# A four-layer convolution kernel: building the second row of sampling weights one slot earlier, and the distance weights too

## The chip, the cores and the metric

The kernel runs on one core of a Trainium2 chip. A core has five engines that run side by side and wait for each other through semaphores: TensorE (PE in the profile), VectorE (DVE), ScalarE (ACT), GpSimd (POOL) and SyncE (SP), which here only issues transfers. The metric is the time of one launch on the device, in microseconds, as the median of several runs.

## The reference, cut to what matters

The input is 16 images of 128 channels and 56x56 pixels. Four layers follow each other, each with a group normalisation in front and a residual sum behind it: a whitening, a deformable convolution (the stage that the change touches), a windowed attention, and a masked 3x3 convolution. Everything is float32.

```python
x = x + _L0_conv_ref(_gn(x), ...)      # whitening
x = x + _L1_conv_ref(_gn(x), ...)      # deformable convolution, 16 groups of 8 channels, 9 taps
x = x + _L2_conv_ref(_gn(x), ...)      # attention in 7x7 windows
x = x + _L3_conv_ref(_gn(x), ...)      # mask, relu, 3x3 convolution

# inside _L1_conv_ref
offset = x1 @ off_w + off_b
mask = softmax((x1 @ mask_w + mask_b).reshape(N, H, W, G, P), -1)
# for each pixel, group and tap: a bilinear sample at the tap's place plus its offset, times its mask
samp = (v00 * (1 - wx) + v01 * wx) * (1 - wy) + (v10 * (1 - wx) + v11 * wx) * wy
out = einsum('hwpc,hwp->hwc', samp, m)
out = out @ out_w + out_b
```

## The kernel before, in words

Offsets are taken to be below one pixel (a flag leads to a slow general path where they are not; it isn't taken here). Then the nine bilinear samples of a pixel all lie in the 5x5 pixels around it, and the deformable convolution becomes 25 shifted copies of the image, each times a weight of its own for each pixel and group, summed up.

The image is held in 112 tiles (one for each partition) of 7 rows by 4 pixels. A *chunk* c (0 to 6) is one row of every tile. For each chunk the engines do this:

- TensorE projects offsets and mask logits (`project`, L702 and L705), in two halves of two pixels. ScalarE copies each half out (`copy_offsets`, L1219).
- ScalarE turns the offsets of a half into "hats", the three distance weights of a tap (`hats`, L1227 to L1233, five instructions and the read of an accumulator). It does the exponential of the mask (`exp_mask`, L1238).
- VectorE does the rest of the softmax (`shift_mask` L1637 and L1638, `sum_mask` L1644 and L1645, `norm_mask` L1650), multiplies the mask into the hats (`rows_by_mask`, L1657), and builds the 25 weights in three blocks, `by_row(n, c, 0)`, `by_row(n, c, 1)` and `by_row(n, c, 2)`. A block is one multiplication (L1669) and three additions into `kw[c % 2]` (L1675). `kw` has two buffers, which GpSimd clears (L550) once the multiplies of two chunks before are through.
- VectorE multiplies five shifts at a time with their weights (`multiply(n, c, dy)`, L1692, dy 0 to 4) into one of two product buffers, and TensorE sums them in PSUM with ten pairs of matmuls by the identity (`sum_taps(n, c, dy)`, L879 and L881). With two buffers `multiply` can be at most two ahead of `sum_taps`.
- `taps_sum`, `turn_sum`, `turned_sum`, `project_out` and `sampled` (L1247, L889, L1253, L897, L1259) take the sum of chunk c - 1 out during chunk c.

A *slot* c.d below is chunk c with dy = d; a sampling stage has 35 slots, 0.0 to 6.4. Each engine has its own list of instructions, in an order written out by hand in its `sample_tiles`, slot for slot. Into the slots of image i + 1 the rest of image i is woven: `after_windows(i, q)` with q = 2s and 2s + 1, s being the slot's number. On VectorE these are the statistics of the window tokens (slots 0.1 and 0.2, behind a transfer), their softmax (1.2, L1873, which needs TensorE's L924), the sums of the attention output (2.2 to 3.3, L1888, each needing TensorE's L979), the third group normalisation (3.4), the mask of the last layer (4.0 to 4.2: L1901, L1903 to L1925, L1928, L1932) and the sums of the last convolution (from 5.1, L1937). On TensorE they are L913, L924, L969, L979 and the convolution L683.

There are 16 sampling stages. The first, of image 0, has nothing woven in. The other 15 are the second half of a loop pass (`windows(i, i + 1)` and then `sample_tiles(i + 1, i)`).

The waits that matter: `multiply(n, c, dy)` with dy below 3 needs block dy of its chunk (`k_s`); `hats(n, c, ...)` overwrites what the blocks of chunk c - 1 read, and so waits for all three of them (`k_s.at(n, 3 * c)`); `rows_by_mask` needs both halves of the hats (`ht_s`); the first block of a chunk waits for the result of `rows_by_mask`, then tells ScalarE that the logits are read (`rw_s`), and waits until GpSimd has cleared `kw`.

Of the kernel before, what the change touches and what calls it, by code (L numbers as in the profile page):

```python
# [112 lines left out]
def build(nc, a):  # L113
    with ExitStack() as ctx:
# [249 lines left out]
        def alone(eng):  # L364
            eng.sem_inc(s_passed, 1)
# [23 lines left out]
        def offsets_of(c):  # L389
            return (om_later, hat_later) if c else (om_first, hat_first)  # L390
# [666 lines left out]
        def _(act):  # L1057
# [147 lines left out]
            def by_half(v, half):  # L1205
                return v.rearrange("p (q t g) -> p q t g", t=T4, g=G1)[:, :, 2 * half:2 * half + 2, :]

            def hats_of(n, c, half):
                hat = offsets_of(c)[1]
                return [by_half(hat[0:PT, k, :, :].rearrange("p c n -> p (c n)"), half) for k in range(3)]  # L1210

            def copy_offsets(n, c, half):

                act.wait_ge(of_p.sem, of_p.at(n, 2 * c + half + 1))
                if c:
                    act.wait_ge(rw_s.sem, rw_s.at(n, c))
                else:
                    act.wait_ge(y1_g.sem, y1_g.at(n))
                nc.scalar.activation(by_half(offsets_of(c)[0][0:PT, :], half),  # L1219
                                     ps[0:PT, off_bank(c):off_bank(c) + 2, 0:OFFS].rearrange("p t (q g) -> p q t g", g=G1),  # L1220
                                     ACT.Copy).then_inc(of_c.sem, 1)

            def hats(n, c, half):
                h, offs = hats_of(n, c, half), by_half(offsets_of(c)[0][0:PT, 0:2 * HN], half)
                act.wait_ge(of_c.sem, of_c.at(n, 2 * c + half + 1))
                act.wait_ge(k_s.sem, k_s.at(n, 3 * c))
                nc.scalar.activation(h[1], offs, ACT.Abs)  # L1227
                nc.scalar.activation(h[2], offs, ACT.Relu)
                nc.scalar.activation(h[0], offs, ACT.Relu, scale=-1.0).then_inc(of_h.sem, 1)
                act.wait_ge(of_h.sem, of_h.at(n, 2 * c + half + 1))  # L1230
                own.step(nc.scalar.activation(offs, h[1], ACT.Relu, bias=neg1[0:PT, :],
                                              accum_out=near[0:PT, 2 * c + half:2 * c + half + 1]))
                nc.scalar.activation(h[1], h[1], ACT.Copy, scale=-1.0, bias=1.0).then_inc(ht_s.sem, 1)  # L1233
# [6 lines left out]
            def taps_sum(n, c):  # L1240
                act.wait_ge(pr_u.sem, pr_u.at(n, (c + 1) * SHIFTS))
                if c == 0:
                    for u in range(2):
                        act.wait_ge(wf_out[u].sem, wf_out[u].at(n, 0))
                else:
                    act.wait_ge(dc_p.sem, dc_p.at(n, c))
                nc.scalar.activation(total[:, 0, :], ps[:, 3, :], ACT.Copy)  # L1247
                nc.scalar.activation(total[:, 1, :], ps[:, 4, :], ACT.Copy).then_inc(sum_s.sem, 1)

            def turned_sum(n, c):  # L1250
                act.wait_ge(dc_p.sem, dc_p.at(n, c + 1))
                act.wait_ge(oo_p.sem, oo_p.at(n, c))
                nc.scalar.activation(dc.rearrange("c (p t) -> c p t", t=T4),  # L1253
                                     ps[:, 5, 0:T4 * PT].rearrange("c (t p) -> c p t", t=T4), ACT.Copy
                                     ).then_inc(dc_s.sem, 1)
# [57 lines left out]
            def sample_tiles(n, i):  # L1313
                copy_offsets(n, 1, 0)
                for c in range(TR):
                    ahead = c + 1 < TR
                    for dy in range(SHIFTS):
                        s = c * SHIFTS + dy
                        if c and dy == 0:
                            taps_sum(n, c - 1)  # L1320
                        elif c and dy == 1:
                            turned_sum(n, c - 1)
                        elif c and dy == 2:
                            sampled(n, c - 1)
                        if ahead and dy == 0:
                            copy_offsets(n, c + 1, 1)
                        elif ahead and dy == 2:
                            exp_mask(n, c + 1)
                        if i is not None:
                            after_windows(i, 2 * s)  # L1330
                        if ahead and 0 < dy < 3:
                            hats(n, c + 1, dy - 1)
                        elif c + 2 < TR and dy == 4:
                            copy_offsets(n, c + 2, 0)
                        if i is not None:
                            after_windows(i, 2 * s + 1)
# [41 lines left out]
        def _(dve):  # L1378
# [13 lines left out]
            with dve.Fori(0, N // 2) as i:  # L1392
                own.turn(i, DVE_A)
                for u in range(2):
                    n = i * 2 + u
# [234 lines left out]
            def logits_of(c):  # L1630
                return offsets_of(c)[0][0:PT, 2 * HN:]
# [21 lines left out]
            def rows_by_mask(n, c):  # L1653
                logits, hat = logits_of(c), offsets_of(c)[1]
                dve.wait_ge(ht_s.sem, ht_s.at(n, 2 * c + 2))
                ownm.settle()
                ownm.mark(V.tensor_tensor(hat[0:PT, :, 1, :], hat[0:PT, :, 1, :],  # L1657
                                          logits.rearrange("p (a n) -> p a n", a=1).to_broadcast([PT, 3, HN]),
                                          ALU.mult))

            def by_row(n, c, bb):

                tt, hat = terms if c else om_first, offsets_of(c)[1]
                if bb:
                    dve.wait_ge(k_s.sem, k_s.at(n, 3 * c + bb))
                else:
                    ownm.settle()
                    dve.sem_inc(rw_s.sem, 1)
                ownm.step(V.tensor_tensor(tt[0:PT, :].rearrange("p (a n) -> p a n", a=3), hat[0:PT, :, 0, :],  # L1669
                                          hat[0:PT, bb, 1:2, :].to_broadcast([PT, 3, HN]), ALU.mult))  # L1670
                if bb == 0:
                    dve.wait_ge(k_z.sem, k_z.at(n, c + 1))
                for aa in range(3):
                    k5 = kw[c % 2][0:PT, :].rearrange("p (y x n) -> p x y n", y=5, x=5)[:, aa:aa + 3, bb:bb + 3, :]
                    ins = V.tensor_tensor(k5, k5, tt[0:PT, aa * HN:(aa + 1) * HN].rearrange(  # L1675
                        "p (x y n) -> p x y n", x=3, y=3), ALU.add)
                    if aa == 2:
                        ins.then_inc(k_s.sem, 1)
                    else:
                        ownm.step(ins)  # L1680
# [258 lines left out]
            def sample_tiles(n, i):  # L1939
                dve.wait_ge(cp_img.sem, cp_img.at(n))  # L1940
                alone(dve)
                for c in range(TR):
                    ahead = c + 1 < TR
                    for dy in range(SHIFTS):
                        s = c * SHIFTS + dy
                        multiply(n, c, dy)
                        if dy == 0:
                            by_row(n, c, 1 if c else 2)
                        elif c and dy == 1:
                            by_row(n, c, 2)  # L1950
                        if i is not None:
                            after_windows(i, 2 * s)
                        if ahead and dy == 1:
                            shift_mask(n, c + 1)
                        if c and dy == 3:
                            sampled_stats(ownm, n, c - 1)
                        if not ahead and dy == 0:
                            V.tensor_reduce(near[0:PT, NEAR:NEAR + 1], near[0:PT, 0:NEAR], AX.X, ALU.add).then_inc(nf_d.sem, 1)
                        if not ahead and dy == 4:
                            dve.wait_ge(nf_p.sem, nf_p.at(n))  # L1960
                            far_flag(n)
                        if i is not None:
                            after_windows(i, 2 * s + 1)
                        if ahead and dy == 3:
                            sum_mask(n, c + 1)
                            norm_mask(n, c + 1)
                            rows_by_mask(n, c + 1)
                        elif ahead and dy == 4:
                            by_row(n, c + 1, 0)

            def rest(i):
                for q in range(2 * TR * SHIFTS):
# [76 lines left out]
```

## Time and profile before

| | |
|---|---|
| median of 3 runs | 10516.98 us (10495.94 to 10546.21) |
| the profiled execution | 10495.94 us, its span 10494.0 us |
| busy over the span | PE 8547.4 us (81%), DVE 7405.7 us (71%), ACT 3939.7 us (38%), POOL 202.9 us (2%) |
| mean granted clock of TensorE | 0.881 of full speed |

A share of busy time is a mean over stages with different limits. What a change inside the sampling stage is worth is read from the timelines of that stage: which engine waits there, and for what. In a timeline each row gives the start, the duration, the engine, the line and the operation, and in brackets how long the engine had been idle before it and what ended that.

### The profile page before, as it was taken

To read this page: it belongs to the slowest core of one execution; us is meant where nothing else is said; L and a number is where in the kernel's file an instruction comes from. 1 tells how busy PE (TensorE), PEld (TensorE's weight loads), DVE (VectorE), ACT (ScalarE), POOL (GpSimd) and SP (SyncE) were. 2 spreads that over 40 slices of the span, in tenths; PEclk is the share of its full clock that TensorE was granted. 3 is DMA by queue.
4 is the path that set the end of the run, shared out by engine and by line. 5 is a ranking of instruction groups with operands and counts; after the bars stand their busy time and mean duration, and the time that the engine had idled before them with its cause. 6 is when DMAs were issued, how large, how long until landed. Compare 5 with 4: busy or idle time off the path is not lost.

```text
span 10494.0 us, 288483 instructions
## 1 busy us (share of the span) xinstructions
PE 8547.4 (81%) x124030; PEld 4636.8 (44%) x124030; DVE 7405.7 (71%) x8856; ACT 3939.7 (38%) x6092; POOL 202.9 (2%) x254
## 2 busy tenths in 40 slices
PE   6478888887887888788888878888887888888887
PEld 5324444353443435344353534435353443435444
DVE  2487777668677776867677687767768776786763
ACT  0034434253443425334342533434353343434332
POOL 0000000000000000000000000000000000000000
PEclk7579898998989899898899889898998988899898
DMA  4001101111110111111011111101111110111101
GB/s 108 6 12 36 45 21 46 33 38 36 41 45 20 43 36 37 37 40 45 19 45 36 35 39 33 52 20 43 32 41 39 31 52 20 44 29 42 41 22 52
DMA packets 230327, 391.83 MB, mean 37 GB/s; under 512 B 25200, under 2 KB 166480, under 8 KB 221776
## 3 DMA queue, kind: packets, MB, share of 16 engines
q1 hardware_dynamic: 229008, 372.66, 12.9%
q8 instruction: 1020, 16.71, 0.7%
q14 instruction: 299, 2.45, 0.1%
HBM read 192.47 MB, written 130.55 MB: 31 GB/s over the span
## 4 chain that ended last, share of the span: by engine, by line
PE 59%; DVE 22%; issue 10%; ACT 6%; DMA 1%; DVEq 0%; SPq 0%; POOL 0%; ACTq 0%; POOLq 0%
PE ps L879 10%; PE ps L683 7%; PE ps L748 7%; DVE arena L1692 4%; PE ps L781 4%; PE ps L979 4%; PE ps L705 3%; PE ps L797 3%; PE ps L969 3%; PE ps L756 3%; DVE arena L1747 3%; PE ps L770 2%; PE ps L702 2%; DVE arena L1787 2%; DVE arena L1669 1%
## 5 line engine op out<-in xcount | busy, mean ns | idle before, releaser
L879 PE MATMUL ps<-arena,ident 64*64 64x512 f32 x5600 | 1768.6, 683 | 702.8 <-DVE arena L1692 699.5
L881 PE MATMUL ps<-arena,ident 48*64 48x512 f32 x5600 | 1776.9, 684 | 36.8 <-issue 36.8
L1692 DVE TENSOR_TENSOR arena<-arena 112x2560 f32<-112x2560 f32 x560 | 1578.3, 2819 | 108.7 <-PE ps L881 102.1
L879 PEld LDWEIGHTS ps<-arena,ident 64*64 64x64 f32 x5600 | 491.4, 150 | 1757.3 <-issue 1747.3
L748 PE MATMUL ps<-arena,wqk 128*128 128x400 f32 x2048 | 933.5, 576 | 198.6 <-DVE arena L1796 126.2
L683 PE MATMUL ps<-vp,convw 128*128 128x448 f32 x2016 | 819.1, 549 | 23.6 <-ACT vp L1298 23.6
L1781 DVE COPY arena<-ps 128x400 f32<-128x400 f32 x512 | 292.8, 572 | 732.4 <-PE ps L748 731.1
L1675 DVE TENSOR_TENSOR arena<-arena 112x576 f32<-112x576 f32 x1008 | 764.2, 758 | 34.9
L1219 ACT ACTIVATE arena<-ps 112x864 f32<-112x864 f32 x224 | 199.5, 890 | 1527.7 <-PE ps L705 1523.0
L1787 DVE TENSOR_REDUCE arena<-ps 128x16 f32<-128x800 f32 x512 | 504.7, 986 | 345.0 <-PE ps L770 341.5
L797 PE MATMUL ps<-arena 64*64 64x33 f32 x32768 | 644.0, 230 | 106.8 <-issue 59.1
L781 PE MATMUL ps<-ident,arena 128*128 128x128 f32 x4096 | 595.6, 292 | 145.4 <-ACT arena L1095 43.3
L797 PEld LDWEIGHTS ps<-arena 64*64 64x64 f32 x32768 | 579.3, 144 | 203.9 <-issue 203.3
L1669 DVE TENSOR_TENSOR arena<-arena 112x1728 f32<-112x1728 f32 x336 | 655.2, 1950 | 0.2 <-DVE arena L1657 0.2
L756 PE MATMUL ps<-wv,arena 128*64 128x256 f32 x4096 | 615.4, 425 | 47.3 <-ACT arena L1165 34.7
L748 PEld LDWEIGHTS ps<-arena,wqk 128*128 128x128 f32 x2048 | 349.2, 203 | 682.8 <-ACT arena L1152 212.9
L1159 ACT ACTIVATE arena<-arena 128x800 f32<-128x800 f32 x512 | 447.2, 873 | 377.4 <-DVE arena L1789 372.9
L683 PEld LDWEIGHTS ps<-vp,convw 128*128 128x128 f32 x2016 | 366.5, 189 | 462.6 <-issue 438.9
L770 PEld LDWEIGHTS ps<-arena 32*64 32x64 f32 x32768 | 405.8, 136 | 352.1 <-issue 344.1
L781 PEld LDWEIGHTS ps<-ident,arena 128*128 128x128 f32 x4096 | 473.0, 148 | 192.4 <-issue 137.6
L770 PE MATMUL ps<-arena 32*64 32x50 f32 x32768 | 469.9, 234 | 79.4 <-DVE arena L1789 38.3
L1165 ACT ACTIVATE arena<-ps 128x512 f32<-128x512 f32 x512 | 305.6, 597 | 603.5 <-PE ps L781 603.1
(287 smaller groups left out, 12889.5 us busy)
## 6 DMA issues: line engine op xcount, KB each, us to landing
windows_out<-arena SPq DMA_DIRECT2D x1024, 100.0 KB
arena<-windows_out SPq DMA_DIRECT2D x224, 256.0 KB, 4.0
arena<-windows_out SPq DMA_DIRECT2D x224, 192.0 KB, 3.4
arena<-in_wqk SPq DMA_DIRECT2D x16, 2048.0 KB, 8.3
arena<-in_x_t SPq DMA_DIRECT2D x16, 1568.0 KB, 10.7
arena<-in_x SPq DMA_DIRECT2D x16, 1568.0 KB, 7.8
arena<-arena SPq DMA_DIRECT2D x32, 784.0 KB
out_x<-xb SPq DMA_DIRECT2D x112, 224.0 KB, 2.0
```

What stands on the lines that cost most here:

```text
L683: mm = nc.tensor.matmul(ps[:, bank, 0:CH], weights[:, tap, :], vp[:, ROWS * k + dy:ROWS * k + dy + ROWS, dx:dx + W], start=(tap == 0), sto ...
L748: nc.tensor.matmul(ps[:, 5 - m % 2, 0:NWY * NTOK], wqk[:, m * C:(m + 1) * C], xwb[b % 2][:, :, 0:NTOK], start=True, stop=True).then_inc(qk ...
L756: mm = nc.tensor.matmul(ps[hh * SLOT:(hh + 1) * SLOT, 4, wi * 256:(wi + 1) * 256], xwb[b % 2][:, 2 * pr + wi, :], wv[:, hh * 256:(hh + 1) ...
L770: mm = nc.tensor.matmul(ps[wi * SLOT:(wi + 1) * SLOT, r, place * NTOK:(place + 1) * NTOK], qk[b % 2][32 * r:32 * r + 32, m, w:w + SLOT], q ...
L781: mm = nc.tensor.transpose(ps[:, 4 + q, k * C:(k + 1) * C], e_sb[u][:, 8 * q + 2 * k:8 * q + 2 * k + 2, :], ident)
L797: mm = nc.tensor.matmul(ps[wi * SLOT:(wi + 1) * SLOT, 6 + hh, (kk * 4 + r) * VD:(kk * 4 + r + 1) * VD], et[u][hh * SLOT:(hh + 1) * SLOT, a ...
L879: nc.tensor.matmul(ps[half, 3, :], ident[0:SLOT, 0:SLOT], prod[0:SLOT, ring(c, dy), dx, :], start=(s < 2), stop=(s >= TAPS - 2), skip_grou ...
L881: mm = nc.tensor.matmul(ps[half, 4, :], ident[SLOT:PT, SLOT:], prod[SLOT:PT, ring(c, dy), dx, :], start=(s < 2), stop=(s >= TAPS - 2), ski ...
L1669: ownm.step(V.tensor_tensor(tt[0:PT, :].rearrange("p (a n) -> p a n", a=3), hat[0:PT, :, 0, :], hat[0:PT, bb, 1:2, :].to_broadcast([PT, 3, ...
L1675: ins = V.tensor_tensor(k5, k5, tt[0:PT, aa * HN:(aa + 1) * HN].rearrange("p (x y n) -> p x y n", x=3, y=3), ALU.add)
L1692: V.tensor_tensor(prod[0:PT, ring(c, dy), :, :].rearrange("p k (n e) -> p k n e", e=CG), taps.to_broadcast([PT, SHIFTS, N64, CG]), for_tap ...
L1787: ownb.step(V.tensor_reduce(mxs[u].rearrange("p (r m) -> p r m", r=4), sv, AX.X, ALU.max))
```

## The change

On VectorE the three weight blocks of a chunk move one place ahead. Block 0 of chunk c + 1 goes from slot c.4 (behind `multiply`) to slot c.3 (behind `rows_by_mask`), block 1 from slot (c+1).0 to slot c.4, and block 2 from slot (c+1).1 to slot (c+1).0. Blocks 0 and 1 of chunk 0 are built before the stage, block 2 of chunk 0 stays in slot 0.0. On ScalarE the two halves of `hats` of chunk c + 1 move from slots c.1 and c.2 to c.0 and c.1. No instruction is added or removed.

```diff
@@ ScalarE, sample_tiles
                         if i is not None:
                             after_windows(i, 2 * s)
-                        if ahead and 0 < dy < 3:
-                            hats(n, c + 1, dy - 1)
+                        if ahead and dy < 2:
+                            hats(n, c + 1, dy)
                         elif c + 2 < TR and dy == 4:
                             copy_offsets(n, c + 2, 0)
@@ VectorE, sample_tiles
                         multiply(n, c, dy)
                         if dy == 0:
-                            by_row(n, c, 1 if c else 2)
-                        elif c and dy == 1:
                             by_row(n, c, 2)
                         if i is not None:
                             after_windows(i, 2 * s)
...
                             sum_mask(n, c + 1)
                             norm_mask(n, c + 1)
                             rows_by_mask(n, c + 1)
+                            by_row(n, c + 1, 0)
                         elif ahead and dy == 4:
-                            by_row(n, c + 1, 0)
+                            by_row(n, c + 1, 1)
```

## Rows read from the trace of the kernel before

**Rows 1.** The page: busy time, share of the span, instructions.
```profile
PE 8547.4 (81%) x124030; PEld 4636.8 (44%) x124030; DVE 7405.7 (71%) x8856; ACT 3939.7 (38%) x6092; POOL 202.9 (2%) x254
```

**Rows 2.** Waits, whole span: who for whom, us in total, times, longest.
```profile
PE ps L879 <- DVE arena L1692: 699.5, 136, 13.6
```

**Rows 3.** Windows: a whole sampling stage of the loop, and image 0's.
```profile
1134.90:1461.00 326.10, 272.10 (x2766) 121.04 (x2766) 255.06 (x221) 97.50 (x156) 7.16 (x5) 0.89 0.13 38
623.00:867.00 244.00, 182.89 (x937) 68.19 (x937) 220.80 (x167) 73.03 (x126) 9.91 (x13) 0.84 0.02 7
```

**Rows 4.** Timeline of VectorE, slots 0.4 to 1.4.
```profile
1165.51 2.82 DVE L1692 TENSOR_TENSOR arena<-arena 112x2560 f32<-112x2560 f32 x1
1168.24 1.95 DVE L1669 TENSOR_TENSOR arena<-arena 112x1728 f32<-112x1728 f32 x1
...
1172.61 2.83 DVE L1692 TENSOR_TENSOR arena<-arena 112x2560 f32<-112x2560 f32 x1
...
1196.55 0.69 DVE L1873 TENSOR_REDUCE t8s<-ps 128x8 f32<-128x512 f32 x1 [5.19 <-PE ps L924]
...
1204.30 1.96 DVE L1657 TENSOR_TENSOR arena<-arena 112x1728 f32<-112x1728 f32 x1 [0.59 <-ACT arena L1233]
1206.18 2.82 DVE L1692 TENSOR_TENSOR arena<-arena 112x2560 f32<-112x2560 f32 x1
```

**Rows 5.** Timeline of TensorE, slots 0.4, 1.1 and 1.4.
```profile
1168.47 0.94 PE L879 MATMUL ps<-arena,ident 64*64 64x512 f32 x1 [3.78 <-DVE arena L1692]
...
1172.89 3.79 PE L913 MATMUL ps<-arena 128*128 128x64 f32 x32
...
1192.60 0.64 PE L879 MATMUL ps<-arena,ident 64*64 64x512 f32 x1
...
1195.33 0.47 PE L924 MATMUL ps<-arena 32*64 32x64 f32 x16
...
1209.14 1.08 PE L879 MATMUL ps<-arena,ident 64*64 64x512 f32 x1 [5.51 <-DVE arena L1692]
```

**Rows 6.** Timeline of VectorE, slots 2.3, 2.4 and 3.3.
```profile
1253.41 2.82 DVE L1692 TENSOR_TENSOR arena<-arena 112x2560 f32<-112x2560 f32 x1
...
1307.40 0.69 DVE L1888 SCALAR_TENSOR_TENSOR xb<-ps,cols,xb 128x448 f32<-128x448 f32 x1 [6.23 <-PE ps L979]
```

**Rows 7.** Timeline of TensorE, slots 2.4, 3.4, 4.1, 4.2 and 4.4.
```profile
1261.07 0.64 PE L879 MATMUL ps<-arena,ident 64*64 64x512 f32 x1
...
1317.42 1.08 PE L879 MATMUL ps<-arena,ident 64*64 64x512 f32 x1 [7.02 <-DVE arena L1692]
...
1338.88 1.08 PE L879 MATMUL ps<-arena,ident 64*64 64x512 f32 x1 [5.52 <-DVE arena L1692]
...
1358.63 1.08 PE L879 MATMUL ps<-arena,ident 64*64 64x512 f32 x1 [13.38 <-DVE arena L1692]
...
1372.46 0.61 PE L879 MATMUL ps<-arena,ident 64*64 64x512 f32 x1 [0.20 <-DVE arena L1692]
```

**Rows 8.** Timeline of ScalarE, slots 2.0, 2.1 and 4.0.
```profile
1226.90 1.02 ACT L1309 ACTIVATE arena<-ps 128x1024 f32<-128x1024 f32 x1 [3.96 <-PE ps L969]
...
1231.14 0.69 ACT L1227 ACTIVATE arena<-arena 112x576 f32<-112x576 f32 x1
...
1233.90 0.68 ACT L1233 ACTIVATE arena<-arena 112x576 f32<-112x576 f32 x1
...
1329.54 3.00 ACT L1292 ACTIVATE vp<-xb,sm 128x3136 f32<-128x3136 f32 x1
```

**Rows 9.** Timeline of VectorE, slots 4.0 and 4.1.
```profile
1332.58 3.42 DVE L1901 TENSOR_REDUCE arena<-vp 128x56 f32<-128x3136 f32 x1 [2.58 <-ACT vp L1292]
...
1338.65 1.95 DVE L1669 TENSOR_TENSOR arena<-arena 112x1728 f32<-112x1728 f32 x1
...
1342.89 1.78 DVE L1903 TENSOR_TENSOR arena<-vp 128x1568 f32<-128x1568 f32 x1
```

**Rows 10.** Timeline of VectorE in the stage of image 0.
```profile
704.98 2.83 DVE L1692 TENSOR_TENSOR arena<-arena 112x2560 f32<-112x2560 f32 x1 [0.67 <-PE ps L881]
```

## The prediction

> **What bounds the kernel now.** I read the page first. TensorE is busy for 81% and VectorE for 71% of the span [rows 1], so neither is the bound everywhere, and the sum of busy time decides nothing: the change adds no instruction. Next the waits. TensorE stood still for 699.5 us because a product of VectorE's L1692 was not there [rows 2]. That is 44 us for each of the 16 sampling stages, and it is the only large wait that this change can touch. The windows show a loop stage: 326.1 us, of which TensorE is busy for 272 and VectorE for 255 [rows 3]. So the two take turns as the bound. Last come the timelines of one such stage, slot by slot, since the order inside the stage is all that changes.
>
> TensorE waits for products in slot 0.4 (3.78 us), 1.4 (5.51), 3.4 (7.02), 4.1 (5.52) and 4.2 (13.38) [rows 5, 7], and once more in 0.2, where a transfer is late and nothing is moved. Everywhere else it runs without a gap for products. In slots 0.4, 1.4 and 3.4 the release is exact: the multiply of slot 1.4 starts at 1206.18 and lasts 2.82 us [rows 4], and TensorE starts at 1209.14 [rows 5]. Slot 4.4 is a wait of only 0.20 us [rows 7]: there the product comes just in time.
>
> **Price of a block.** A block from its start at 1168.24 to the multiply behind it at 1172.61 is 4.37 us [rows 4]. Where something independent follows, it is 4.24 (1338.65 to 1342.89) [rows 9]. In its new place block 0 stands right behind the instruction whose result it needs, and the multiply behind it needs nothing of it, so I take 4.3, between the two.
>
> **What moves on VectorE.** Count the work ahead of each multiply. Ahead of slots c.2 and c.3 it is as before. Ahead of c.4, (c+1).0 and (c+1).1 one more block is done. So no product can come earlier through this order, and three of five come up to 4.3 us later. Only what stands behind the removed block in slots 1.1 to 6.1 can gain it back, and only if VectorE didn't start that stretch later. Slot by slot:
>
> - *Slot 0.4.* TensorE already waits, so the whole block is added: +4.3. The multiplies of 1.0 and 1.1 are later as well, but TensorE needs that of 1.1 only at 1192.60 [rows 5], 20 us after the sums of 0.4 ended at 1172.89; there is no wait.
> - *Slot 1.4.* VectorE would be back on its old time at 1.2, but there it waits 5.19 us for TensorE's L924 [rows 4]. Between the sums of 0.4 and L924 TensorE has work of its own all the way, so L924 is 4.3 later, and VectorE starts from it late. Then block 0 of chunk 2 is put in: a second +4.3. Taken off is the wait of 0.59 for the last of the hats [rows 4], which are now made a slot earlier. Net +3.7. So the two delays add up and aren't one and the same.
> - *Slot 2.4.* VectorE is tied to TensorE's L979 here, as in all of slots 2.2 to 3.3. The multiply would end near 1260.5 (it starts at 1253.41 [rows 6], plus 4.3 plus 2.82) in a frame in which TensorE wants it at 1261.07 [rows 7]. It fits with 0.5 us to spare: 0.
> - *Slot 3.4.* VectorE waited 6.23 us for L979 in 3.3 [rows 6], so it starts on TensorE's time. TensorE waits already (7.02): +4.3. This goes on through the projection to ScalarE's L1292 at 1329.54 [rows 8] and to L1901, for which VectorE waited 2.58 [rows 9], so that all of it is 4.3 later.
> - *Slots 4.1 and 4.2.* Behind the multiply of 4.1 block 2 used to stand, from 1338.65 to 1342.89, ahead of the long chain of the mask, which TensorE waits 13.38 us for. Now it is gone: -4.24. The wait of 4.2 shrinks to about 9, and 3.4 and 4.2 together are nothing.
> - *Slot 4.4.* Block 0 of chunk 5 goes ahead of a product that was just in time: +4.3 less 0.2 = +4.1, a wait that is new.
> - *The rest to 6.4.* VectorE waits for TensorE or is ahead of it; 0, as long as it is ahead by more than 4.3, for TensorE has the convolution beside the sums.
>
> **The clock.** TensorE's sums after 3.78 us of waiting took 4.42 us (1168.47 to 1172.89), those of slot 1.1 2.73 (1192.60 to 1195.33) [rows 5]: it came back at the lower of its two levels (1.2 instead of 2.4 GHz) and went up within them. The waits that grow had that cost before. The new one of 4.4 has not. Its cost lies between 0 (the clock holds) and 2.7 (all ten pairs at half rate, twice the 2.73); the nearest wait, that of 3.78, cost 1.7, and as this one is a little longer I take 1.9. The Trainium skill (TensorE: Matmul & The Clock Gate, Part 1: The HAM clock gate) has the array at half rate after idling until sustained work releases it. Taken for the whole of the sums that gives the upper end, and a total 12 us higher.
>
> **What moves on ScalarE.** The hats take 3.44 us (1231.14 to the end at 1234.58) [rows 8]. In slot c.0 they stand ahead of `turned_sum` and of the copies that TensorE waits for, and they wait for block 2, now in the same slot. The tightest place is 2.0: hats would run between the copy of the offsets and L1309, ahead of which ScalarE was idle for 3.96 us [rows 8]. They fit with 0.5 to spare. If that cover is gone, up to 1 us is lost there. In slots 4.0 and 4.1 they fall into the waits of the mask chain. The logits are released a little earlier, but the copy that waits for that also waits for the projection, so nothing is gained. GpSimd clears the buffer right after the multiplies of two chunks before, still most of a chunk ahead of block 0. The transfer behind the third block of chunk 0 is released as before.
>
> **Image 0** has nothing woven in. Its 244 us are 221 of VectorE [rows 3], whose order doesn't matter. Small waits such as 0.67 for a free product buffer [rows 10] go: about 1 us a chunk, -6.
>
> **The sum.** A loop stage: 4.3 + 3.7 + 0 + 4.3 - 4.24 + 4.1 + 1.9 = 14.1; 15 of them 211; with image 0, +205. The profiled execution took 10496 (span 10494), which gives 10701. It was the fastest of three; on the median of 10517 it gives 10722. I say 10712, between the two; the other cases are reckoned from the same middle, 10507.
>
> **The rivals.**
> - *Extra stalls.* The two half-microsecond margins (product of 2.4, hats of 2.0) don't hold, and a new wait brings the lower clock again. For it: they are thin. Against it: the frame moves with TensorE. Up to 3.6 us a stage more, +54: about 10766.
> - *A delay is swallowed once.* The delays of 0.4 and 1.4 (8.0 us) don't reach the end of the stage, because some wait on ScalarE or a transfer absorbs them. Against it: TensorE has no gap between the sums of 1.4 and 3.4 but waits of 1 to 2 us for copies that follow itself. Left: 15 x 6.1 - 6 = +86, about 10593.
> - *Nothing measurable.* TensorE's waits in the x.4 slots end with something else that happens to come with the product, and only the swap 3.4 against 4.2 remains. With image 0 about 10501. Against it: the exact releases above.
> - *Faster.* The block taken from slot 4.1 counts in full and the one put in 3.3 not: this decides if L1292 isn't held by the product of 3.4. Then the chain of the mask starts on its old time and ends 4.24 earlier, and with the other insertions hidden by an L979 or L924 that comes later than VectorE: -4.24 x 15 - 6 = -70, about 10437. Against it: ScalarE starts L1292 right behind a projection that TensorE does after these sums [rows 7, 8].
>
> **How the numbers follow.** The sum as above 0.62 (its own range: 12 to 17 us a stage, 10680 to 10765), extra stalls 0.13, swallowed 0.12, nothing 0.06, faster 0.07. A measurement here tells 0.5% (53 us) from no change. Faster 0.07, same 0.06, slower 0.87. The range leaves out the last two cases and reaches to the others: 10590 to 10780.
>
> **What would show it.** In the profile after: the wait PE L879 for DVE L1692 up from 699.5 to about 880; the waits in 0.4 near 8 us, 1.4 near 9, 3.4 near 11, 4.2 down to 9, and one of over 4 in 4.4 where there was 0.2; VectorE's busy time the same; the 0.59 for L1233 gone. The prediction is wrong if the wait in 4.4 stays below 1 us, if that of 1.4 stays at 5.5 (the delays being one and the same), or if the chain from L1292 starts on its old time.

## The result

| | before | after |
|---|---|---|
| median (4 runs each) | 10516.78 us (10495.94 to 10546.21) | 10774.61 us (10751.04 to 10804.42) |
| the profiled execution | 10495.94 us | 10798.85 us, its span 10797.0 |
| mean granted clock | 0.881 | 0.863 |

The ratio is 1.0245 (1.0209 to 1.0280): the change costs 258 us where the prediction said 205 (10712, range 10590 to 10780). The side was right, and so was nearly every slot; the loss is a quarter larger than the sum made it. The sum's own range ended at 10765, so the measured time is outside that and inside the stated range only because this one reached out for the rival of extra stalls.

The busy line of the page answers to [rows 1].

```profile
PE 8673.5 (80%) x124030; PEld 4679.3 (43%) x124030; DVE 7407.0 (69%) x8856; ACT 3939.5 (36%) x6092; POOL 204.5 (2%) x254
```

The waits over the whole span (total us, times, longest) answer to [rows 2].

```profile
PE ps L879 <- DVE arena L1692: 891.2, 131, 11.5
```

VectorE has the same work, 7407.0 us where it had 7405.7. The wait rose from 699.5 to 891.2 us (predicted: about 880), although its longest single one fell from 13.6 to 11.5. TensorE's busy time is up by 126 us with the same 124030 matmuls: part of them ran at the lower clock.

The windows of the same loop stage and of image 0 (stretch, its us, then busy us of PE, PEld, DVE, ACT and POOL, granted clock, DMA share, GB/s) answer to [rows 3].

```profile
1140.30:1480.60 340.30, 275.08 (x2770) 121.67 (x2774) 254.92 (x220) 97.41 (x156) 7.16 (x5) 0.88 0.12 37
624.00:870.00 246.00, 173.02 (x933) 65.95 (x933) 221.27 (x167) 70.57 (x122) 8.27 (x13) 0.81 0.02 7
```

The loop stage went from 326 to 340 us with the same 255 us of VectorE. That of image 0 is 2 us longer in this pair, not 6 shorter.

Now VectorE, slots 0.3 to 1.4, which answers to [rows 4] (start, duration, engine, line, operation, in brackets the idle time before it).

```profile
1168.92 1.96 DVE L1657 TENSOR_TENSOR arena<-arena 112x1728 f32<-112x1728 f32 x1
1171.04 1.96 DVE L1669 TENSOR_TENSOR arena<-arena 112x1728 f32<-112x1728 f32 x1 [0.15 <-DVE arena L1657]
1173.03 2.34 DVE L1675 TENSOR_TENSOR arena<-arena 112x576 f32<-112x576 f32 x3
1175.29 2.82 DVE L1692 TENSOR_TENSOR arena<-arena 112x2560 f32<-112x2560 f32 x1
...
1205.59 0.69 DVE L1873 TENSOR_REDUCE t8s<-ps 128x8 f32<-128x512 f32 x1 [6.40 <-PE ps L924]
...
1212.77 1.96 DVE L1657 TENSOR_TENSOR arena<-arena 112x1728 f32<-112x1728 f32 x1
1214.88 1.96 DVE L1669 TENSOR_TENSOR arena<-arena 112x1728 f32<-112x1728 f32 x1 [0.16 <-DVE arena L1657]
...
1219.14 2.82 DVE L1692 TENSOR_TENSOR arena<-arena 112x2560 f32<-112x2560 f32 x1
```

Block 0 now stands between L1657 and the multiply, twice in this stretch. The wait of 0.59 for L1233 is gone. The wait for L924 is a little longer, 6.40 for 5.19: as the prediction had it, VectorE was ahead again by slot 1.2, and TensorE had kept the delay. New is the bracket of 0.15 to 0.16: the block waits for the result of the instruction right ahead of it.

TensorE in slots 0.4, 1.4, 2.4, 3.4, 4.1, 4.2 and 4.4 answers to [rows 5, 7].

```profile
1178.25 1.08 PE L879 MATMUL ps<-arena,ident 64*64 64x512 f32 x1 [8.50 <-DVE arena L1692]
...
1222.10 1.08 PE L879 MATMUL ps<-arena,ident 64*64 64x512 f32 x1 [9.42 <-DVE arena L1692]
...
1273.30 0.64 PE L879 MATMUL ps<-arena,ident 64*64 64x512 f32 x1
...
1334.03 1.08 PE L879 MATMUL ps<-arena,ident 64*64 64x512 f32 x1 [11.51 <-DVE arena L1692]
...
1355.03 1.08 PE L879 MATMUL ps<-arena,ident 64*64 64x512 f32 x1 [4.21 <-DVE arena L1692]
1370.55 1.08 PE L879 MATMUL ps<-arena,ident 64*64 64x512 f32 x1 [8.06 <-DVE arena L1692]
1388.88 1.08 PE L879 MATMUL ps<-arena,ident 64*64 64x512 f32 x1 [4.70 <-DVE arena L1692]
```

Three waits grew (8.50 for 3.78, 9.42 for 5.51, 11.51 for 7.02), those of 4.1 and 4.2 shrank (4.21 for 5.52, 8.06 for 13.38), 2.4 has none, and in 4.4 there is one of 4.70 where there was 0.20.

Behind the third wait the chain goes on through ScalarE's L1292 to VectorE's L1901, which answers to [rows 8, 9]; then come the rows of slots 4.3 and 4.4, with the block now ahead of the product of 4.4.

```profile
1345.70 3.00 ACT L1292 ACTIVATE vp<-xb,sm 128x3136 f32<-128x3136 f32 x1
...
1348.72 3.42 DVE L1901 TENSOR_REDUCE arena<-vp 128x56 f32<-128x3136 f32 x1 [2.00 <-ACT vp L1292]
...
1352.06 2.82 DVE L1692 TENSOR_TENSOR arena<-arena 112x2560 f32<-112x2560 f32 x1
1354.79 1.79 DVE L1903 TENSOR_TENSOR arena<-vp 128x1568 f32<-128x1568 f32 x1
...
1381.66 1.96 DVE L1669 TENSOR_TENSOR arena<-arena 112x1728 f32<-112x1728 f32 x1 [0.16 <-DVE arena L1657]
...
1385.92 2.82 DVE L1692 TENSOR_TENSOR arena<-arena 112x2560 f32<-112x2560 f32 x1
```

L1903 follows the multiply of 4.1 directly: the block that stood ahead of it is gone. ScalarE's L1292 keeps its place behind TensorE: in the mean of the stages it starts 0.89 us behind the start of the sums of 4.0 both before and after, and so 5.6 us later behind those of 3.3 (28.1 for 22.5). One stage can be an odd one, so the same was read from all 15 loop stages: the mean distance from the start of one slot's sums to the start of the next one's.

| from, to | before | after | change | predicted |
|---|---|---|---|---|
| 0.3, 0.4 | 7.10 | 11.60 | +4.5 | +4.3 |
| 0.4, 1.0 | 14.81 | 16.15 | +1.3 | 0 |
| 1.3, 1.4 | 8.30 | 12.20 | +3.9 | +3.7 |
| 2.3, 2.4 | 9.99 | 9.98 | 0.0 | 0 |
| 3.3, 3.4 | 10.12 | 14.61 | +4.5 | +4.3 |
| 3.4, 4.0 | 11.47 | 12.60 | +1.1 | 0 |
| 4.1, 4.2 | 19.75 | 15.52 | -4.2 | -4.24 |
| 4.3, 4.4 | 7.70 | 12.20 | +4.5 | +4.1 |
| 4.4, 5.0 | 12.52 | 14.49 | +2.0 | +1.9 |
| whole stage, 0.0 to the end of 6.4 | 315.6 | 332.7 | +17.1 | +14.1 |

15 times 17.1 is 257 us, close to the 258 between the medians. They needn't agree that well: the table sets one execution of each kernel against the other, and these lie 303 us apart. Before's was the fastest of its four and after's near its slowest, and the time between stages, which nothing here moves, scatters between 299 and 304 us a pass from run to run.

### The profile page after: what moved, and what is told of

Same layout as the page of the kernel before. It is cut to its first block, busy times and chain, and to the rows that moved or that the text cites. A ratio compares the mean times of both kernels' runs of the same rounds, so it can differ in the third digit from the quotient of the medians.

```text
span 10797.0 us, 288663 instructions
## 1 busy us (share of the span) xinstructions
PE 8673.5 (80%) x124030; PEld 4679.3 (43%) x124030; DVE 7407.0 (69%) x8856; ACT 3939.5 (36%) x6092; POOL 204.5 (2%) x254
## 4 chain that ended last, share of the span: by engine, by line
PE 59%; DVE 24%; issue 10%; ACT 5%; DMA 1%; DVEq 0%; SPq 0%; POOL 0%; ACTq 0%; POOLq 0%
PE ps L879 11%; PE ps L748 7%; PE ps L683 7%; DVE arena L1692 4%; PE ps L781 4%; PE ps L705 4%; PE ps L979 3%; PE ps L756 3%; PE ps L797 3%; PE ps L969 3%; DVE arena L1747 3%; PE ps L770 2%; PE ps L702 2%; DVE arena L1669 2%; DVE arena L1675 2%
## 5 line engine op out<-in xcount | busy, mean ns | idle before, releaser
L879 PE MATMUL ps<-arena,ident 64*64 64x512 f32 x5600 | 1814.6, 699 | 895.2 <-DVE arena L1692 891.2
L881 PE MATMUL ps<-arena,ident 48*64 48x512 f32 x5600 | 1822.6, 700 | 34.2 <-issue 34.2
L1219 ACT ACTIVATE arena<-ps 112x864 f32<-112x864 f32 x224 | 199.6, 891 | 1861.4 <-PE ps L705 1856.7
L1669 DVE TENSOR_TENSOR arena<-arena 112x1728 f32<-112x1728 f32 x336 | 656.1, 1953 | 18.6 <-DVE arena L1657 12.9
```

The source lines that it names most:

```text
L879: nc.tensor.matmul(ps[half, 3, :], ident[0:SLOT, 0:SLOT], prod[0:SLOT, ring(c, dy), dx, :], start=(s < 2), stop=(s >= TAPS - 2), skip_grou ...
L881: mm = nc.tensor.matmul(ps[half, 4, :], ident[SLOT:PT, SLOT:], prod[SLOT:PT, ring(c, dy), dx, :], start=(s < 2), stop=(s >= TAPS - 2), ski ...
```

## The experiments

Each kernel is a variant of the kernel before, if nothing else is said. "Start-to-start" and "a stage" are means over the 15 loop stages, as in the table above. In variants with a constant at the top of the file every line below it has a number higher by one.

**Only VectorE's part.** The kernel after, with the hats back in their old slots.

```diff
-                        if ahead and dy < 2:
-                            hats(n, c + 1, dy)
+                        if ahead and 0 < dy < 3:
+                            hats(n, c + 1, dy - 1)
```

> Only VectorE's blocks are moved, the hats of ScalarE stay in slots c.1 and c.2. My theory (all of the loss comes from products that are one block later in slots 0.4, 1.4, 3.4 and 4.4): the whole loss is here, 17 to 18 us for each of the 15 loop stages, the 0.6 us wait for the last of the hats in 1.4 back again; 255 to 275 us over the kernel before, 2.4 to 2.6%. Rival (the hats, now ahead of the copies that TensorE waits for, carry part of the loss): at least 3 us a stage less, below 210 us.

Measured: ratio 1.0247 (1.0221 to 1.0273), the loss of the whole change. The wait for the products is 908.1 us. The row of VectorE's timeline in slot 1.3:

```profile
1217.44 1.96 DVE L1657 TENSOR_TENSOR arena<-arena 112x1728 f32<-112x1728 f32 x1 [0.60 <-ACT arena L1233]
```

VectorE's order alone makes the loss. In slot 1.4 the wait of 0.60 for the hats is back, and the start-to-start from 1.3 is 12.79 instead of 12.20: the 0.59 that the prediction took off was worth 0.59 in that slot.

**Only the hats.**

```diff
-                        if ahead and 0 < dy < 3:
-                            hats(n, c + 1, dy - 1)
+                        if ahead and dy < 2:
+                            hats(n, c + 1, dy)
```

> Only the hats are moved, VectorE keeps its order. Then the hats of slot c.0 wait for a block that VectorE builds in slot c.1, and ScalarE stands still with its copies behind it. My theory: this costs where a copy is due at once. In slot 2.0 the block is ready at 1229.5 us in the frame of the kernel before and the hats end at 1232.9, where L1309 ran at 1226.9: about 5 us and the lower clock behind it, 5 to 8 us a stage, 80 to 120 us in all. The waits for products stay at 700 us. Rival (the hats are a free move, as 62% of ScalarE's time is idle): no change within 0.3%.

Measured: 1.0102 (1.0073 to 1.0130), some 107 us. The timelines of ScalarE and TensorE in slot 2.0, and then the waits over the span:

```profile
1230.44 0.69 ACT L1227 ACTIVATE arena<-arena 112x576 f32<-112x576 f32 x1 [6.64 <-DVE arena L1675]
...
1234.94 1.82 PE L969 MATMUL ps<-arena 64*32 64x64 f32 x96 [5.16 <-ACT arena L1309]
```
```profile
PE ps L879 <- DVE arena L1692: 603.2, 133, 8.5
...
PE ps L969 <- ACT arena L1309: 150.5, 60, 5.6
```

With block 2 still in slot 2.1, the hats stand ahead of TensorE's copies and wait 6.64 us for it. TensorE's L969 then waits 5.16 us for L1309, and 2.0 to 2.1 is 6.3 us longer. The wait by that name was 68.3 us in the kernel before. A stage loses 7.9 us. So the two halves of the change aren't independent: without the early block the early hats cost 1%, with it nothing. The timeline of ScalarE in the kernel after, slot 2.0, shows how tightly they fit: there is no idle time left ahead of L1309, where there were 3.96 us [rows 8], and 2.0 to 2.1 is as before.

```profile
1235.74 0.67 ACT L1227 ACTIVATE arena<-arena 112x576 f32<-112x576 f32 x1
...
1238.49 0.69 ACT L1233 ACTIVATE arena<-arena 112x576 f32<-112x576 f32 x1
1239.18 1.02 ACT L1309 ACTIVATE arena<-ps 128x1024 f32<-128x1024 f32 x1
```

The expectation that the wait for products stays at 700 us failed (603.2). The distance from 4.1 to 4.2 didn't change (19.8 us); L897, held up by ScalarE's L1253, which comes behind the hats, now stands in the middle of it with a wait of 3.5 us of its own, and the one for the product falls from 13.4 to 8.4 (means of the stages). A total by name isn't a price.

**The early blocks of one chunk at a time.** A tuple picks the chunks c whose three blocks are built a slot early; the hats stay.

```diff
+EARLY = (1,)
...
-                            by_row(n, c, 1 if c else 2)
-                        elif c and dy == 1:
+                            by_row(n, c, 2 if c == 0 or c in EARLY else 1)
+                        elif c and c not in EARLY and dy == 1:
                             by_row(n, c, 2)
...
                             rows_by_mask(n, c + 1)
+                            if c + 1 in EARLY:
+                                by_row(n, c + 1, 0)
                         elif ahead and dy == 4:
-                            by_row(n, c + 1, 0)
+                            by_row(n, c + 1, 1 if c + 1 in EARLY else 0)
```

Chunk 1 (the insertion in slot 0.3):

> Blocks moved for chunk 1 alone (VectorE only, hats as before). Does each place pay for itself? My theory: the wait in 0.4 grows by 4.5 us and TensorE's work behind it runs longer at the lower clock (about 1.5, which the whole change showed and I had left out); nothing comes back in chunk 1, as VectorE waits for L924 in 1.2. 5.5 to 6.5 us a stage, 80 to 100 us in all. Rival (delays within one wait for TensorE are swallowed, so that 0.4 and 1.4 count once): the stage ends less than 2 us later.

Chunk 2 (slot 1.3):

> Blocks moved for chunk 2 alone. My theory: the wait of 1.4 grows from 5.5 to 10.0 us, and the clock behind it was low before: 4.5 us a stage that stay to the end, 68 us in all (0.6%). Rival (VectorE's waits for L979 in 2.2 and 2.3 make it up, or 1.4 was only late because 0.4 was): below 20 us.

Chunk 4 (put into slot 3.3, taken from 4.1):

> Blocks moved for chunk 4 alone: the swap of 3.4 against 4.2. My theory: TensorE starts the sums of 3.4 4.5 us later and those of 4.1 5 to 6 us later, and then starts those of 4.2 only 0.5 to 1.5 us later than before, since the chain of the mask is shorter by a block: 1 us a stage, 8 to 23 us in all, not to be told from no change by its time. Rival for a gain (L1292 isn't held by the product of 3.4): 4.2 starts 4 us earlier, -60 us. Rival for a loss (nothing comes back): 4.5 us or more at the end of the stage, +70 us.

Chunk 5 (slot 4.3):

> Blocks moved for chunk 5 alone (VectorE only). My theory: a new wait of 4.3 us in slot 4.4 and 1.9 us of lower clock in its sums, 6.2 us a stage to the end, 93 us in all (0.9%). Rival (the convolution woven in behind makes up for it): below 30 us.

Chunks 3 and 6 (slots 2.3 and 5.3, `EARLY = (3, 6)`):

> Blocks moved for chunks 3 and 6 alone, the two places where I found no wait (slots 2.4 and 5.4). My theory: no slot's start moves by more than 0.5 us, time unchanged within 0.3%. Rival (the margin of half a microsecond in 2.4 doesn't hold): a wait for the product in 2.4 and the lower clock, 2 to 3.6 us a stage, 30 to 54 us.

| early | ratio | interval | a stage, by the trace |
|---|---|---|---|
| chunk 1 | 1.0079 | 1.0050 to 1.0109 | +4.5 in 0.4, +6.1 at the end |
| chunk 2 | 1.0064 | 1.0041 to 1.0086 | +4.5 in 1.4, +4.2 at the end |
| chunk 4 | 1.0011 | 0.9997 to 1.0025 | +4.5 in 3.4, -4.2 in 4.2, +0.8 between, +2.5 at the end (1.5 of it from 0.4 to 1.0, where nothing was moved) |
| chunk 5 | 1.0119 | 1.0083 to 1.0154 | +4.5 in 4.4, +2.0 behind it, +6.4 at the end |
| chunks 3 and 6 | 0.9999 | 0.9978 to 1.0019 | none beyond the scatter of the clock, -1.1 at the end |

The excesses add up to 2.7%, and the whole on VectorE was 2.47% (2.21 to 2.73); with the five intervals that is agreement within some 0.6%. By the traces the five ends of a stage add up to 18.1 us, and VectorE's part alone has 18.0. The delays of the slots do add, one behind the other, as the sum took them; nothing swallows one. The rows of the first sums: chunk 1 in slot 0.4, chunk 2 in 1.4, chunk 4 in 3.4 and 4.2, chunk 5 in 4.4.

```profile
1173.97 1.08 PE L880 MATMUL ps<-arena,ident 64*64 64x512 f32 x1 [7.74 <-DVE arena L1693]
```
```profile
1209.10 1.08 PE L880 MATMUL ps<-arena,ident 64*64 64x512 f32 x1 [9.99 <-DVE arena L1693]
```
```profile
1324.18 1.08 PE L880 MATMUL ps<-arena,ident 64*64 64x512 f32 x1 [11.50 <-DVE arena L1693]
...
1360.61 1.08 PE L880 MATMUL ps<-arena,ident 64*64 64x512 f32 x1 [9.42 <-DVE arena L1693]
```
```profile
1387.67 1.08 PE L880 MATMUL ps<-arena,ident 64*64 64x512 f32 x1 [4.70 <-DVE arena L1693]
```

Chunk 4 is the pure swap: TensorE waits 4.5 us longer in 3.4, 4 less in 4.2, and the time hardly moves. Chunk 5 costs as much as chunk 1 or more (the intervals overlap, and 125 us is above the 93 expected) although its wait is the shortest: it makes a wait where there was next to none and brings the lower clock with it. Chunks 3 and 6 hold the same moves and cost nothing; in the traces the sums of 2.4 and 5.4 start without a wait.

**A pad instead of the block.** Is it the work ahead of the product, or its place? One, and then four, idle multiplications of the size of L1669 ahead of the multiply of slot 0.4; nothing moved.

```diff
+                            if c == 0:
+                                own_hat = offsets_of(1)[1][0:PT, :, 0, :]
+                                for _ in range(1):
+                                    ownm.settle()
+                                    ownm.mark(V.tensor_tensor(terms[0:PT, :].rearrange("p (a n) -> p a n", a=3), own_hat,
+                                                              own_hat, ALU.mult))
```

> The order of before, with one more multiplication of VectorE (112x1728, as L1669, result unused) ahead of the multiply of slot 0.4 in each stage. Nothing is moved. My theory (only the lateness of the product counts): the sums of 0.4 start 2.0 us later and all slots behind keep that, 2 to 3 us a stage, 30 to 45 us. For the lower clock: if its cost grows with the wait, the start of 1.0 moves by 0.3 to 1 us more than that of 0.4; if it doesn't, by the same.

> As the one before with four such multiplications, 8.1 us. My theory: the sums of 0.4 start 8.1 us later; nothing comes back up to 1.2, since TensorE gets L924 to VectorE later as well; 8 to 10.5 us a stage, 120 to 160 us in all. For the lower clock: if its cost grows with the wait, 1.0 moves by 1.5 to 2.5 us more than 0.4; if it has a ceiling that the whole change had reached, by about 1; if the wait doesn't matter, by less than 0.5.

Measured with one: 1.0007 (0.9993 to 1.0021), some 10 us where 30 to 45 were expected. With four: 1.0145 (1.0119 to 1.0172), some 150 us, as expected. The rows: with one, the first sum of 0.4; with four, the pads and the first sum.

```profile
1169.07 1.08 PE L879 MATMUL ps<-arena,ident 64*64 64x512 f32 x1 [6.01 <-DVE arena L1692]
```
```profile
1173.94 7.94 DVE L1972 TENSOR_TENSOR arena<-arena 112x1728 f32<-112x1728 f32 x4
1181.79 2.82 DVE L1692 TENSOR_TENSOR arena<-arena 112x2560 f32<-112x2560 f32 x1
...
1184.76 1.08 PE L879 MATMUL ps<-arena,ident 64*64 64x512 f32 x1 [11.65 <-DVE arena L1692]
```

In the trace one pad moves the start of 0.4 by 2.0 us a stage and four by 8.0, which reach the end of the stage as 2.7 and 8.2. So by the trace any VectorE work ahead of this product is paid in full, block or not, and with four pads the timed runs say the same. With one they don't show it: 40 us by the trace were only 10 in time. The profiled execution of one pad (10567) lay 10 us above its median, and that of the kernel before, which it is set against, 50 us below the median of the kernel before in these runs (10546); no run separates this from a delay that is partly regained.

**The other way round: the masks later.** If TensorE waits for the product of c.4, less work ahead of it should gain. `sum_mask`, `norm_mask` and `rows_by_mask` go from ahead of the multiply of c.4 to behind it, with block 0.

```diff
-                        if ahead and dy == 3:
+                        if ahead and dy == 4:
                             sum_mask(n, c + 1)
                             norm_mask(n, c + 1)
                             rows_by_mask(n, c + 1)
-                        elif ahead and dy == 4:
                             by_row(n, c + 1, 0)
```

> The opposite direction: the rest of the softmax and the multiplication of the mask into the hats (L1644, L1645, L1650, L1657, 4.4 us) go from slot c.3 to slot c.4, behind its multiply. Only the product of c.4 changes its place, 4.4 us earlier; no other is later. My theory: the wait of 0.4 (3.8 us) goes and with it the lower clock (1.6), that of 1.4 (5.5) shrinks to about 1.1 and the clock stays up behind it (1.5 to 2), that of 3.4 shrinks by 4.4, of which the chain of the mask passes on only the 2.6 that VectorE waited for L1292; 4.4 gives nothing. 12 to 15 us a stage, 180 to 225 us in all, 10290 to 10340 us. Rival (what TensorE gains in one slot it waits for in the next, as VectorE's sum of work is the same): within 0.5%.

Measured: 0.9897 (0.9873 to 0.9921), 108 us gained where 180 to 225 were expected. The wait of 1.4 for the product is all but gone, but others stand in its place: in the mean of the stages TensorE waits for the product 3.5 us in 2.0 and 2.5 us in 4.0, where it waited in neither. The waits over the span, and the copy of the offsets in ScalarE's timeline, slot 1.4:

```profile
PE ps L879 <- DVE arena L1692: 594.8, 181, 13.6
...
ACT arena L1219 <- DVEq L1668: 165.3, 24, 8.7
```
```profile
1217.59 0.89 ACT L1219 ACTIVATE arena<-ps 112x864 f32<-112x864 f32 x1 [7.34 <-DVEq L1668]
```

In the kernel before the second of these was 4.7 us. ScalarE's copy of the next offsets overwrites the logits, which are released behind `rows_by_mask`. By the slots, the sums of 0.4 start 3.0 us earlier and those of 1.4 8.0, but those of 2.1 only 4.4: the time from the end of the sums of 1.4 to the start of those of 2.0 grows by 3.2, and the sums of 2.0 take 5.4 us for 3.1, at the lower clock. The 4.4 us gained in 3.4 are 2.6 by slot 4.0. A stage ends 6.5 us earlier, and that of image 0 takes 231.4 us for 223.7.

Only where it pays, chunks 0 and 3:

```diff
-                        if ahead and dy == 3:
+                        if ahead and dy == (4 if c in (0, 3) else 3):
                             sum_mask(n, c + 1)
                             norm_mask(n, c + 1)
                             rows_by_mask(n, c + 1)
-                        elif ahead and dy == 4:
+                        if ahead and dy == 4:
                             by_row(n, c + 1, 0)
```

> The softmax moved behind the multiply in slots 0.4 and 3.4 alone. Question: where did the rest of the 14 us go that I had reckoned for it? My theory now: with it moved everywhere VectorE had no wait left from 0.4 to 2.0, its own work was the bound, and the copies of the offsets behind slots 1.4 and 3.4 waited for the logits to be read; so moving it in 1.4 gained nothing that lasted. Then this kernel ends a stage as early as with all six moved, 6 to 7 us, 80 to 110 us in all. Rival (each place counts for itself, 4 us lost by leaving 1.4 as it was): 2 to 3 us a stage, 30 to 50 us in all.

Measured: 0.9908 (0.9885 to 0.9931), the same as all chunks within the intervals. That is 97 us, as the theory had it, but by the trace a stage ends only 4.2 us earlier, between the theory (6 to 7) and its rival (2 to 3). The wait of L1219 for the release fell to 29.9 us, so it is nearly gone, and the gain is no larger: the release isn't what held the missing part back. Which wait does stays open.

All masks late, and the front of the mask's chain later in chunk 4 too, so that less stands ahead of the products of 4.1 and 4.2:

```diff
-                        elif ahead and dy == 2:
+                        elif ahead and dy == (3 if c == 4 else 2):
                             exp_mask(n, c + 1)
...
-                        if ahead and dy == 1:
+                        if ahead and dy == (3 if c == 4 else 1):
                             shift_mask(n, c + 1)
```

> The kernel with the softmax moved behind the multiply of slot c.4 (the experiment before), and for chunk 5 also shift_mask (L1637 and L1638, 1.9 us) and its exponential moved from slots 4.1 and 4.2 to 4.3. My theory: from L1901 to the multiply of 4.3 VectorE is the bound, so the sums of 4.2 and 4.3 start 1.9 us earlier and the stage ends 1.9 us earlier: 28 us less than with the softmax alone, about 10410 us on a chip on which the kernel before takes 10520. Rival (the bound there is something else, or the exponential comes too late for slot 4.4): no gain, 10435 or more.

Measured: 10392.87 us, ratio 0.9862 (0.9842 to 0.9881), 1.4% faster than before and the fastest kernel here. Against all masks late that is another 0.35% where 28 us (0.27%) were expected, but the two intervals overlap. By the traces a stage is 1.3 us shorter than with the masks alone, of 1.9 expected, and from 4.1 to 4.2 the sums start 18.1 us apart instead of 19.8.

## Why the prediction was right, and where it was off

- **TensorE waits for the product of c.4, exactly.** Right. Each block put ahead of one came out in full (4.5 each, in four slots), each by itself and together; one pad and four moved slot 0.4 by their own length in the trace.
- **Slots 2.4 and 5.4, nothing.** Right: chunks 3 and 6 alone give 0.9999. The half microsecond of margin in 2.4 and the other half in slot 2.0 on ScalarE held: the sums of 2.4 have no wait in the kernel after, and 2.0 to 2.1 is no longer than before.
- **Slot 1.4 is a second delay, net +3.7.** Right in kind (+3.9): chunk 2 alone costs +4.5, and the 0.59 of the hats was a real 0.59.
- **3.4 against 4.2.** Right: +4.5 and -4.2; chunk 4 alone gives 1.0011.
- **4.4 and the clock behind it.** Right: +4.5 for 4.1, and +2.0 for 1.9. The 0.2 should not have been taken off: it was a wait already, not a margin. The two windows cover 4.4 to 5.0 in one stage, in the kernel before and in the kernel after.

```profile
1372.46:1384.98 12.52, 12.52 (x48) 4.90 (x48) 12.24 (x10) 1.86 (x3) 1.43 (x1) 1.00 0.00 1
```
```profile
1388.88:1404.50 15.62, 15.62 (x48) 5.64 (x48) 14.20 (x11) 1.87 (x3) 1.43 (x1) 0.80 0.01 4
```

The same 48 matmuls, the granted clock 1.00 and then 0.80. In the mean of the stages the sums of 4.4 took 2.79 us before and 4.63 after. The Trainium skill (TensorE: Matmul & The Clock Gate, Part 1: The HAM clock gate) has the array at half rate after idling until sustained work releases it. The trace agrees, and shows when: in ten of the 15 stages the sums took 4.3 to 4.9 us, so the clock came back within them; in four, of which the window above is one, they took 5.38, near the 5.6 of the lower level throughout; and in one 2.79.

- **The price of a block, 4.3.** Too small: the term was 4.5. From the start of L1657 to that of the multiply it is now 6.37 us (1168.92 to 1175.29) and was 1.88 (1204.30 to 1206.18 [rows 4]), so 4.49. The block itself is 4.25 of it (1171.04 to 1175.29); the rest is that it starts 2.12 behind L1657's start, as it needs its result, and the multiply started 1.88 behind. The prediction named the dependence and priced it too low: with slot 4.4, 1.0 us a stage.
- **"The waits that grow had that cost before", clock 0.** This is the step that failed. From 3.4 to 4.0 the eight kernels that leave that stretch alone (before, only the hats, chunks 1, 2, 5, 3 and 6, both pads) have means of 10.96 to 11.47 us, together 11.20. The three with the longer wait (after, VectorE's part, chunk 4) have 12.24 to 12.69, together 12.51: +1.3, and no value of one group lies in the other. TensorE's idle time within the stretch is 0.98 us in all eleven, so it is the clock. It is not a little more in each stage. Here are the stretch in one stage of the kernel before, and in two stages of the kernel after.

```profile
1317.42:1328.65 11.23, 10.25 (x37) 3.19 (x37) 10.59 (x12) 2.16 (x4) 1.43 (x1) 0.79 0.01 1
```
```profile
1334.03:1344.80 10.77, 9.79 (x36) 3.06 (x36) 9.96 (x11) 2.16 (x4) 1.43 (x1) 0.82 0.00 1
1965.84:1981.93 16.09, 15.11 (x37) 4.41 (x37) 11.82 (x13) 2.16 (x4) 1.43 (x1) 0.50 0.00 2
```

In most stages the stretch is no longer than before. But in 14 of the 45 stages with the longer wait (5, 5 and 4 of 15) the granted clock was 0.50 through the whole of it, and it took 16.1 us; of the 120 stages with the wait of 7.0, three did that. From 0.4 to 1.0 the same happens with either wait: 10 of the 90 stages without an insertion, and 10 of the 75 with one, took 21.8 to 23.1 us at 0.50 or close above it. With these the means are 15.30 (14.35 to 16.29) and 16.15 (15.60 to 16.72), and the groups overlap. Without them they don't: 14.2 to 14.6 and 15.0 to 15.2, so some 0.7 us there is shown, most of it in the sums of 0.4. With both, a stage is 4.5 + 3.9 + 4.5 - 4.2 + 4.5 + 2.0 + 1.3 + 0.85 = 17.35, against the 17.1 read.
- **Image 0, -6.** Not there: 2.1 us more in one pair of runs, 0.4 with VectorE's part alone. The small waits of 0.67 us were worth nothing, or something took their place; which of the two stays open.
- **The rivals.** Extra stalls: no new wait of size showed but that of 4.4, which was in the sum, and 2.0 to 2.1 is as before. So its time of 10766, the nearest to the measured one, is so by luck. Swallowed once, nothing, and faster fall by the slots and by the single chunks. L1292 starts later by the full delay (5.6 us), and it was this that "faster" hung on.

The difference to the forecast: 15 x 3.0 us a stage is 45 us and image 0 is 6, together 51 of the 53. Of the 3.0, about 1.0 is the price of a block and the rest the clock behind waits that grew. The sum's own range (12 to 17 us a stage) was made around a clock cost that could only be where a wait was new. (Its upper end is also added up wrongly: 17 us a stage give 10756, not 10765.) That the measured time still lies in the stated range is therefore partly luck: the room was left for stalls that did not come.

## What to carry to other kernels

Where an engine waits exactly for a product, price the work ahead of that product on the producer's queue, slot by slot: work moved earlier across it costs its full length even if nothing is added, and the same move is free where the product is early. Each place counts by itself, as the consumer keeps the delay and the producer waits for the consumer before the next place. Where a wait grows, look at the granted clock stage by stage: a mean can hide a few stages that ran at the lower level all through. And try the opposite move: work put behind the awaited products gained 1.0% here, and 1.4% with the front of the mask's chain later too. That is less than the waits removed, as others took their place.

## What the runs showed of the hardware

- A wait that gets longer can cost clock though the engine came back at the lower level before. In 3.4 it went from 7.0 to 11.5 us, and the whole stretch to 4.0, 15 us of work of TensorE at that level, ran at a granted clock of 0.50 in 14 of 45 stages instead of 3 of 120. In 0.4 twice the wait (3.5 to 8.2 us in the mean) gave some 0.7 us, and the 11.8 us of the four pads no more than that. So it doesn't grow with the wait there.
- TensorE at work doesn't mean the higher level soon: in two of 15 stages of the kernel after, the stretch from 0.4 to 1.0 took 23.11 us at 0.50 with TensorE idle for only 0.98 us of it.

```profile
4986.72:5009.83 23.11, 22.13 (x68) 11.31 (x69) 13.61 (x10) 1.87 (x3) 1.43 (x1) 0.50 0.00 1
```

- The same stretch, 0.4 to 1.0, took from 14.35 to 16.29 us as a mean of 15 stages in the six kernels that have no insertion there, by the clock alone (the idle time is 0.98 us in each), and mostly by how many stages, none to three of 15, ran at 0.50. The Trainium skill (TensorE: Matmul & The Clock Gate, Part 1: The HAM clock gate) says of the slow matmuls behind a start that their number differs between runs of one kernel. The traces show such a difference between the stages of one execution; there are no two profiles of one kernel to compare. A single profile doesn't tell a clock cost of 1 to 2 us a stage in this stretch.
- In one stage the windows from 0.4 to 1.0, of the kernel before and then of the kernel after, have 14.68 and 15.19 us at a granted clock of 0.85 and 0.82, which is the usual case:

```profile
1168.47:1183.15 14.68, 13.70 (x69) 6.91 (x69) 14.40 (x11) 1.86 (x3) 1.43 (x1) 0.85 0.00 1
```
```profile
1178.25:1193.44 15.19, 14.21 (x69) 6.84 (x69) 13.61 (x10) 1.87 (x3) 1.43 (x1) 0.82 0.00 1
```

- An instruction of VectorE that needs the result of the one right ahead of it started 0.24 us later (2.12 behind the other's start) than one that doesn't (1.88).
